# Residual addition of y moved from a TensorE identity product and ScalarE to VectorE, with later head statistics and an earlier reciprocal

## The diff under test

The product with the identity and ScalarE's write of y are replaced, for all tiles, by one VectorE operation (y from PSUM times its unit, plus x), which stands behind the peaks of the step. On TensorE, y takes six full column groups of the weights (the last one padded with zeros in place of a product over 64 rows), the low products of y come at once where no x follows, and the state-space projection and the pair products stand ahead of the transposes of x. On VectorE the statistics of the head come one operation later, their aggregation behind the rounding, and the reciprocal stands between the two factor products. On ScalarE the square of the decay comes later in the step. The tables of idle products have other entries (158 products in place of 195). Full diff:

```diff
@@ -237,9 +237,7 @@
                 broadcast(self.blocks(self.scale, j)[:, i * per_row:(i + 1) * per_row].unsqueeze(2), [P, per_row, QBLOCK]),
                 ALU.mult, ALU.mult)
         if j == 2:
-            last.then_inc(self.rounded, 1)
-            dve.wait_ge(self.rounded, 2 * j + 3)
-            last = nc.vector.tensor_copy(self.down[:, :, k:], self.down[:, :, k - self.again:k])
+            last = nc.vector.memset(self.down[:, :, k:], 0.0)
         last.then_inc(self.quantized, 1)
 
     def turn_rounds(self):
@@ -981,8 +979,7 @@
     HSIDE = -(-inter // P)
     HC = 2 * HSIDE
     whole = inter // P
-    rest = inter - whole * P
-    assert 2 * rest == P and HSIDE * P <= W
+    assert HSIDE * P <= W
     BANK = banks.shape[2]
     edge = inter - BANK
 
@@ -1088,10 +1085,14 @@
     scan_step, gated_ready, pair_done, pair_added = (
         sem("scan_step"), sem("gated_ready"), sem("pair_done"), sem("pair_added"))
 
-    PARTS_IDLE = {3: 8, 4: 4, 5: 3, 10: 4, 11: 3, 12: 2, 16: 16, 17: 8, 18: 10, 21: 8, 22: 20, 23: 16, 24: 12, 25: 9, 27: 5,
-                  35: 12, 36: 12, 37: 12}
-    GATE_IDLE = {1: 18, 2: 7, 3: 6}
-    NORM_IDLE = {}
+    VECTOR_ADDS = 38
+
+    def added_on_vector(n):
+
+        return n < VECTOR_ADDS
+
+    PARTS_IDLE = {3: 10, 5: 5, 6: 7, 17: 10, 25: 8, 26: 3, 35: 8, 36: 20, 37: 20}
+    GATE_IDLE = {1: 18, 2: 7, 3: 6, 20: 16, 21: 5, 22: 5, 23: 6, 24: 4}
 
     span = (-3, turns + Y_BEHIND - 1)
     CLEARED = 6
@@ -1260,6 +1261,11 @@
                                         start=j == 0, stop=j == len(passes) - 1)
             return last
 
+        def low_products(hT):
+            for c in range(HSIDE):
+                last = nc.tensor.matmul(y_ps, hT[:, c], downT_low[:, c], start=False, stop=c == HSIDE - 1)
+            last.then_inc(y_done, 1)
+
         def feed_forward(k):
             x, h = k - 2, k - Y_BEHIND
             if x == 0:
@@ -1275,10 +1281,14 @@
                 wait_some(pe, y_added, through(h - 1))
                 hT = hT_two[(through(h) - 1) % 2]
                 for o in range(2):
-                    for c in range(whole):
+                    for c in range(HSIDE):
                         nc.tensor.matmul(y_ps, hT[:, o * HSIDE + c], downT[:, c], start=o + c == 0, stop=False)
-                    nc.tensor.matmul(y_ps, hT[0:rest, o * HSIDE + whole], downT[0:rest, whole], start=False, stop=False)
-                nc.tensor.matmul(y_ps, ident_y, tile(h), start=False, stop=False)
+                if not added_on_vector(h):
+                    nc.tensor.matmul(y_ps, ident_y, tile(h), start=False, stop=False)
+                if not live(x):
+                    low_products(hT)
+            state_space_project(k - 1)
+            state_space_pair(k)
             idle_products(nc, zeros, idle_ps, PARTS_IDLE.get(x, 0))
             if live(x):
                 pe.wait_ge(parts_ready, 2 * slots_through(x))
@@ -1286,10 +1296,8 @@
                 wait_some(pe, xT_ready, through(x - 1))
                 wait_some(pe, s_normT_ready, heads_before(k))
                 transpose_x(x)
-            if live(h):
-                for c in range(whole):
-                    nc.tensor.matmul(y_ps, hT[:, c], downT_low[:, c], start=False, stop=False)
-                nc.tensor.matmul(y_ps, hT[0:rest, whole], downT_low[0:rest, whole], start=False, stop=True).then_inc(y_done, 1)
+            if live(h) and live(x):
+                low_products(hT)
             if live(x):
 
                 if x == 1:
@@ -1305,11 +1313,8 @@
                 project(x, upT, up_ps, 0, edge).then_inc(gate_done, 1)
                 project(x, upT, up_ps, edge, inter).then_inc(up_done, 1)
             else:
-                idle_products(nc, zeros, idle_ps, NORM_IDLE.get(x, 0))
                 state_space_transpose(k)
             state_space_bias(k)
-            state_space_project(k)
-            state_space_pair(k + 1)
 
         def state_space_pair(k):
             if k in PAIR_STEP:
@@ -1383,15 +1388,15 @@
                 act.wait_ge(xT_done, through(n))
                 wait_some(act, up_done, through(n - 2))
                 nc.scalar.activation(xT[:, p], xT_ps[:, 0:2 * DC], ACT.Identity).then_inc(xT_ready, 1)
-            n = k - Y_BEHIND
-            if live(n):
-                act.wait_ge(y_done, through(n))
-                nc.scalar.activation(tile(n), y_ps, ACT.Identity, scale=units[:, 2:3]).then_inc(y_added, 1)
             if slot_live(k - 1):
                 wait_some(act, rounded, slots_through(k - 2))
                 for i, (_, cols) in enumerate(slot_pieces(k - 1)):
                     act.wait_ge(t_ready, pieces_through(k - 2) + i + 1)
                     nc.scalar.activation(magic[:, cols], t_all[:, 1 - p, cols], ACT.Abs, scale=MAGIC).then_inc(magic_ready, 1)
+            n = k - Y_BEHIND
+            if live(n) and not added_on_vector(n):
+                act.wait_ge(y_done, through(n))
+                nc.scalar.activation(tile(n), y_ps, ACT.Identity, scale=units[:, 2:3]).then_inc(y_added, 1)
             state_space_projections(k)
             state_space_evict(k)
             if k + 3 < tiles:
@@ -1420,6 +1425,7 @@
                 wait_some(act, summed, slots_through(k - 1))
                 nc.scalar.activation(t_all[:, 1 - p, inter:W], tile(n), ACT.Identity, bias=shift[:, 1 - p:2 - p],
                                      scale=rstd[:, 1 - p:2 - p]).then_inc(norm_ready, 1)
+            state_space_taylor(k)
             state_space_logarithms(k)
             if k + 3 >= tiles:
                 row_sums(k + 3)
@@ -1486,6 +1492,9 @@
 
                 wait_some(act, gated_ready, u)
                 nc.scalar.activation(decay, soft, ACT.Exp, scale=a_neg[:], bias=decay_bias[:]).then_inc(decay_ready, 1)
+
+        def state_space_taylor(k):
+            if k in SOFT_STEP:
                 nc.scalar.activation(taylor, soft, ACT.Square, scale=square_scale[:], bias=square_bias[:]).then_inc(taylor_ready, 1)
 
         def state_space_evict(k):
@@ -1587,6 +1596,11 @@
                 wait_some(dve, split_ready, slots_through(k - 2))
                 nc.vector.tensor_reduce(scale[:, p, s], by_block(t[:, cols]), AX_X, ALU.max,
                                         apply_absolute_value=True).then_inc(peaks, 1)
+            n = k - Y_BEHIND
+            if live(n) and added_on_vector(n):
+                dve.wait_ge(y_done, through(n))
+                nc.vector.scalar_tensor_tensor(tile(n), y_ps, units[:, 2:3], tile(n),
+                                               ALU.mult, ALU.add).then_inc(y_added, 1)
             if k in SOFT_STEP:
                 u = SOFT_STEP.index(k)
                 dve.wait_ge(log_ready, u + 1)
@@ -1600,20 +1614,15 @@
             scan_inputs(k)
             scan(k)
             i = head_tile(k, 0)
-            if i is not None:
-                dve.wait_ge(y_added, i + 1)
-                wait_some(dve, s_stats, i)
-                nc.vector.bn_stats(s_bn[:], x_tile(i)).then_inc(s_bn_ready, 1)
             if late:
                 dve.wait_ge(magic_ready, pieces_through(k - 1))
                 wait_some(dve, rounded, slots_through(k - 2))
                 nc.vector.scalar_tensor_tensor(total[:, past], magic[:, past], MAGIC, before[:, past],
                                                ALU.max, ALU.add).then_inc(summed, 1)
             if i is not None:
-                dve.wait_ge(s_bn_ready, i + 1)
-                wait_some(dve, s_rstd_ready, i - 1)
-                wait_some(dve, s_norm_ready, i - 1)
-                nc.vector.bn_aggr(s_mv[:, i % 2], s_bn[:]).then_inc(s_stats, 1)
+                dve.wait_ge(y_added, i + 1)
+                wait_some(dve, s_stats, i)
+                nc.vector.bn_stats(s_bn[:], x_tile(i)).then_inc(s_bn_ready, 1)
             if k in PAIR_STEP:
                 j = PAIR_STEP.index(k)
                 dve.wait_ge(pair_done, j + 1)
@@ -1624,20 +1633,27 @@
                 wait_some(dve, parts_ready, 2 * slots_through(k - 2))
                 nc.vector.scalar_tensor_tensor(on_grid[:, past], magic[:, past], MAGIC, total[:, past], ALU.max,
                                                ALU.subtract).then_inc(rounded, 1)
+            if i is not None:
+                dve.wait_ge(s_bn_ready, i + 1)
+                wait_some(dve, s_rstd_ready, i - 1)
+                wait_some(dve, s_norm_ready, i - 1)
+                nc.vector.bn_aggr(s_mv[:, i % 2], s_bn[:]).then_inc(s_stats, 1)
             if late:
                 dve.wait_ge(rounded, slots_through(k - 1))
-                dve.wait_ge(split_ready, slots_through(k - 1))
                 wait_some(dve, xT_done, through(k - 3))
                 if live(k - 3 - H_BEHIND):
                     hT_wait(dve, k - 3 - H_BEHIND)
                 shape = [P, past_s.stop - past_s.start, QBLOCK // 2, 2]
-                for side, factor in ((0, high), (1, low)):
-                    nc.vector.tensor_tensor(by_pair(parts[:, r, side, past]), by_pair(on_grid[:, past]),
```

(7 more changed lines are left out.)

## The computation

```python
x = x + gated_linear_attention(layernorm(x))     # 256 features, state 128
x = x + ffn(layernorm(x))
x = x + selective_ssm(layernorm(x))              # conv of 4 taps, 16 states
x = x + ffn(layernorm(x))

def ffn(x):                                      # every operand in blocks of 16, FP4 (E2M1)
    gate = fp4_linear(x, w_gate)                 # 256 -> 704
    y = fp4_linear(x, w_up)                      # 256 -> 704
    return fp4_linear(silu(gate) * y, w_down)    # 704 -> 256

def fp4_quant_dequant(x):                        # before each product, on x and on w
    scale = max(max(abs(block)) / 6, 1e-12)
    return nearest_of_grid(block / scale) * scale
```

## Baseline

| | |
|---|---|
| time, median of 3 | 465.0 us (464.98 to 470.26) |
| the profiled execution's own time | 468.03 us |
| its span, slowest core | 466.2 us |
| spans of the 8 cores | 458.2 to 466.2 us |
| mean granted TensorE clock, slowest core | 0.886 of 2.4 GHz |
| busy: PE, PEld, DVE, ACT, POOL | 407.6, 268.2, 345.3, 247.7, 200.5 us |
| chain that ended last | PE 53%, ACT 2%, issue 2%, DVE 1%, DMA 1%, POOL 1% |
| of it, the identity product (line 1281) | 4% |
| of it, the idle products (line 318) | 4% |
| idle products | x195, 27.1 us, 289 ns each |
| ScalarE's write of y (line 1389) | x32, 15.2 us, 474 ns each |
| GpSimd's wait for the reciprocal (line 1206) | 89.6 us |

### Its profile

The page is one execution under the profiler, slowest core; times in us unless marked ns, Lnnn a source line. Parts: engine busy times, 40 slices in busy tenths (PEclk is TensorE's granted clock), DMA queues, the critical chain, the costliest instruction groups (busy, mean ns, idle before and its releaser), DMA issues.

```text
span 466.2 us, 9116 instructions; the slowest of 8 cores (458.2 to 466.2 us)
## 1 busy us (share of the span) xinstructions
PE 407.6 (87%) x3256; PEld 268.2 (58%) x3256; DVE 345.3 (74%) x669; ACT 247.7 (53%) x588; POOL 200.5 (43%) x308
## 2 busy tenths in 40 slices
PE   0847888898666999999999999887999999999976
PEld 0432655656554655577676766555666656666643
DVE  1189779787768797988679966836766988998840
ACT  2412235453368565775597466667557566664320
POOL 2332426343335574676646533633224425564210
PEclk9956778887555788999999999999999999999987
DMA  5860000000000011313211211310032323333322
GB/s 107 193 186 1 0 3 1 3 2 1 2 0 0 2 34 35 68 36 52 53 35 34 63 40 36 36 34 1 0 38 50 75 58 71 68 79 90 91 59 55
DMA packets 60815, 20.92 MB, mean 45 GB/s; under 512 B 53073, under 2 KB 60514, under 8 KB 60770
## 3 DMA queue, kind: packets, MB, share of 16 engines
q1 hardware_dynamic: 60770, 20.34, 20.9%
HBM read 5.64 MB, written 2.10 MB: 17 GB/s over the span
## 4 chain that ended last, share of the span: by engine, by line
PE 53%; ACT 2%; issue 2%; DVE 1%; DMA 1%; POOL 1%; SPq 0%; ACTq 0%; DVEq 0%
PE banks L1259 20%; PE banks L1279 8%; PE banks L1351 6%; PE banks L1281 4%; PE banks L318 4%; PE banks L1291 3%; PE banks L1280 3%; PE banks L1322 2%; PE banks L1253 1%; PE banks L1292 1%; PE banks L1333 1%; DMA f_hT<-f_parts 1%; ACT f_xT L1385 0%; ACT L1409 0%; SPq L1173 0%
## 5 line engine op out<-in xcount | busy, mean ns | idle before, releaser
L1206 POOL TENSOR_TENSOR f_t<-f_t,f_inverse 128x256 f32<-128x256 f32 (+1 forms) x64 | 64.3, 1022 | 89.8 <-DVE f_inverse L1640 89.6
L1259 PE MATMUL banks<-gateT,f_xT 128*128 128x192 f16 (+1 forms) x384 | 68.9, 327 | 5.1 <-ACT f_xT L1385 5.1
L1259 PE MATMUL banks<-upT,f_xT 128*128 128x512 f16 (+1 forms) x384 | 64.9, 321 | 0.0
L1610 DVE SCALAR_TENSOR_TENSOR f_total<-f_magic,f_t 128x960 f32<-128x960 f32 (+2 forms) x38 | 39.3, 1035 | 24.9 <-ACT f_magic L1394 24.8
L1259 PEld LDWEIGHTS banks<-gateT,f_xT 128*128 128x128 f16 x384 | 34.4, 101 | 31.4 <-ACT f_xT L1385 6.9
L1385 ACT ACTIVATE f_xT<-banks 128x512 f16<-128x512 f16 x32 | 19.0, 595 | 55.1 <-PE banks L1253 55.1
L1259 PEld LDWEIGHTS banks<-upT,f_xT 128*128 128x128 f16 x384 | 35.7, 101 | 15.8 <-issue 2.5
L1588 DVE TENSOR_REDUCE f_scale<-f_t 128x60 f32<-128x960 f32 (+2 forms) x38 | 37.6, 989 | 4.1 <-ACT f_t L1421 1.5
L1409 ACT ACTIVATE f_silu<-banks,units 128x704 f32<-128x704 f32 x32 | 27.1, 847 | 23.1 <-PE banks L1259 22.5
L1625 DVE SCALAR_TENSOR_TENSOR f_on_grid<-f_magic,f_total 128x960 f16<-128x960 f32 (+2 forms) x38 | 38.0, 1000 | 0.6
L1394 ACT ACTIVATE f_magic<-f_t 128x256 f32<-128x256 f32 (+1 forms) x64 | 35.4, 593 | 1.2 <-POOL f_t L1206 1.2
(11 more groups left out here) (201 smaller groups left out, 877.7 us busy)
## 6 DMA issues: line engine op xcount, KB each, us to landing
x_res<-L_attn_a_x SPq DMA_DIRECT2D x4, 512.0 KB, 9.8
out<-x_res SPq DMA_DIRECT2D x8, 256.0 KB, 2.2
w_rows<-L_ffn_w_down SPq DMA_DIRECT2D x1, 704.0 KB, 13.6
w_rows<-L_ffn_w_gate SPq DMA_DIRECT2D x1, 640.0 KB, 10.8
w_rows<-L_ffn_w_up SPq DMA_DIRECT2D x1, 640.0 KB, 11.2
f_hT<-f_parts SPq DMA_TRANSPOSE x32, 2.7
w_magic<-f_parts SPq DMA_TRANSPOSE x32, 2.8
w_qkg<-L_attn_a_Wq SPq DMA_DIRECT2D x1, 128.0 KB, 3.8
```

The source lines that it names most:

```text
L1206: nc.gpsimd.tensor_tensor(t, t, broadcast(inverse[:, blocks].unsqueeze(2), [P, blocks.stop - blocks.start, QBLOCK]), ALU.mult).then_inc(t_ ...
L1259: last = nc.tensor.matmul(out[:, first:end], xT[:, n % 2, c], w[:, side, wc, first:end], start=j == 0, stop=j == len(passes) - 1)
L1610: nc.vector.scalar_tensor_tensor(total[:, past], magic[:, past], MAGIC, before[:, past], ALU.max, ALU.add).then_inc(summed, 1)
```

## Measured

The kernel now needs 6.7% less time.

The changed kernel took 436.25 us against 466.85 us for the kernel before, run beside it: ratio 0.9328, 95% interval 0.9252 to 0.9403. In a second comparison (last experiment) the ratio was 0.9254 (0.9212 to 0.9296). The forecast was 456 us, within 448 to 466. Ratios and means over cores leave out the executions in which one die stood at a lower clock and took longer; medians in us are of all.

The account below looks back on a forecast made before the run. TensorE was taken to set the pace in both passes, the second becoming VectorE-bound after the change. Gains of 5 us (first pass), 2 us (second) and 2 us (between) gave 465 - 9 = 456 us, range 448 to 466.

Parts of the forecast that it names:

- the identity product: TensorE, both passes: removing the f32 product with x sheds 23.0 us, 0.72 us per tile; ceiling about 18.6 us.
- the addition: VectorE, both passes: adding x to y costs some 0.43 us a tile, 13.8 us for 32 tiles.
- TensorE busy 20.00 of 20 us: Stretches from 205, 245 and 365 us: matmuls fill TensorE at full clock, so it sets the pace.
- The idle products: Between the passes: y no longer waits for idle products, gaining 2 us.
- First pass: First feed-forward pass, step about 9 us: gain of 0.4 us a step over 12 steps, 5 us.
- Second pass: Second feed-forward pass: becomes bound by VectorE, gaining 0.1 to 0.2 us in each of 13 steps, 2 us together.
- step of 7.4 us: Second pass from 365 us: a step holds 6.8 us of VectorE work, 7.2 us with the addition.
- The rival of the forecast: First pass: VectorE waits in order for y, losing 1 us in 12 steps, 477 us; slower by over 2%: 0.07.

Follow-up runs that it names:

- last experiment: The whole change run again against the kernel before, on the second chip: 434.74 us against 468.31, ratio 0.9254.

## Afterwards

### Why the forecast was wrong

The forecast: the time falls from 465 to 456 us, since TensorE sheds the identity product and VectorE takes on the addition. The direction held; the measured 436 us lies far outside 448 to 466, and the gain, 30.6 us, was three times the 9 us given. In what follows a step is the time from one copy of the transposed x by ScalarE to the next one, and the turn is the long step between the two passes (35.2 us before, 31.2 after).

**The main cause of the outcome.** Three parts of the change on TensorE that have nothing to do with the addition are enough for most of it: the last column group of y filled up from 64 to 128 rows, the new places of the idle products behind the turn between the passes, and the low products of y ahead of the idle ones at the end. The kernel before with only these three took 439.5 us against 468.3, that is 28.8 of the 33.6 us that the whole change gave on the same chip (434.7 us). With everything changed except the addition the kernel took 431.1 us against 460.6 on another chip, and its cores had the same mean span, 425.3 us, as cores of the whole change at like clock. So the move that the forecast was about adds nothing measurable beside the rest.

**The step that failed first: the list of what the change removes.** The forecast priced one item of TensorE's products, the identity product. Of the six full column groups in place of five and a half it said nothing, so it put them at nothing without a reason. The trace of before shows 96 weight loads of 64 rows with 20.7 us of idle ahead of them, 0.22 us each, more than the identity product by its starts (0.54 us a tile, 17 us for 32 tiles; the 23.0 us that the forecast used are records that overlap). Filling the groups alone gave 12.3 us (448.3 against 460.6 us).

**Why it was overlooked.** I took "TensorE busy 20.00 of 20 us" as a TensorE without gaps. It had three gaps of 0.21 us in each step; the matmul records overlap one another and cover them. Only the weight-load records, and the distance from one product's start to the next one's, show them. The Trainium skill, "Perfetto Trace Analysis", section "Identifying the Most-Contended Engine", says that the busy share of matmuls is no good measure of how near TensorE is to its peak, since pipelined instructions look smaller in the trace, and names among others the busy share of the weight loads instead. The trace agrees that it is no good measure, though here it looked too full: the matmul share was 20.00 of 20 us with these gaps in it. The share of the weight loads over the whole kernel, 58% before and 60% after, did not point at them either.

**The idle products.** The forecast gave 2 us for them, between the passes, for a y that no longer waits for them. The five steps behind the turn went from 46.4 to 38.0 us. In one of them twenty idle products, 2.36 us, stood ahead of the transposes of x; ScalarE's order put the magic values behind the transposed x, and VectorE waited 3.53 us for them. In the step ahead of it TensorE had stood almost without work for 2.7 us, and the granted clock then fell to 0.50 for some 3 us; the new tables put sixteen idle products there, the clock stayed at 1.00, and by estimate 1.8 us of that step's 2.75 us of gain are clock. So the new places gain in two ways: idle products left the path, and they filled a wait. With the old tables put back into the changed kernel the five steps took 44.4 us, and the kernel about 5 us more (429.9 against 425.3 us, cores of like clock). At the end, 7.3 us shorter, the forecast had nothing: three times idle products stood between the high and the low products of a y on which the store waited.

**First pass: 0.4 us a step was forecast, 0.94 us measured.** Read from starts, 0.54 us of it are the identity product up to the next product, and 0.40 us the two 64-row gaps ahead of it; each of the two items taken alone shortened the step by 0.5 us (8.38 us with full groups alone, 8.37 with the addition alone moved). The third gap, in the low products, does not show, as TensorE now waits 0.31 us for the copied x there. On VectorE the addition took 479 ns (0.43 us was estimated), and VectorE waited some 0.7 us a step for y, but within a step that TensorE sets.

**Second pass: right in kind, and the size in part by luck.** A bound by VectorE and 2 us of gain were forecast, 0.1 to 0.2 us in each of 13 steps; the last ten steps gained 2.6 us, with VectorE busy 19.56 of 20 us from 365 to 385 us, but it was 0.4 us in each of the last seven (6.92 to 6.52 us) and next to nothing in the three ahead of them. The forecast's step of 7.4 us came from counting matmuls in a window, 365 to 385 us, in which the steps took 8.1 to 8.8 us, and the steady ones behind it take 6.92; the distance of two copies of x is the sound measure. The bound has a second part: with the reciprocal last in VectorE's order the steady step stood at 6.74 us in three kernels that shed different work of TensorE (full groups alone, the addition alone moved, the three TensorE parts), set by the way from the reciprocal over GpSimd and ScalarE back to VectorE's sum. With the new orders it was 6.52 us, and 6.41 with the identity kept. That the reciprocal's new place opened these last 0.2 us is read from the traces; no run moved it alone.

**The addition is worth different sums in different company.** Moved alone in the kernel before, it gave 18.3 us (450.0 against 468.3, ratio 0.9602); beside the other parts, nothing measurable. Alone it also spares ScalarE the wait for y ahead of the magic values, and gives 3.6 us at the turn and 3.8 us at the end, part of which is clock (0.50 of full lasted some 3.4 us there, 6.8 us before). Beside the others TensorE has already been relieved, the new order of ScalarE already has the magic values ahead of y, and VectorE pays: 6.52 us a second-pass step against 6.41 with the identity kept, and 31.2 us at the turn against 29.7. The forecast's 9 us was neither: half of what the move gives alone, and too much for what it gives last. The kernel with the three TensorE parts and the whole change lie 4.8 us apart on the same chip (439.5 and 434.7 us); how much of that is VectorE's and ScalarE's order and how much the place of the state-space products was not taken apart.

**The rival of the forecast,** 477 us because VectorE waits in order for y, did not come. The waits are there, 19.4 us in 13 places, the longest 7.5 us at the turn, but in the steady steps of the first pass VectorE waited 0.7 us for y where before it had waited 1.3 us for the x that ScalarE wrote, and the step followed TensorE.

### What to carry to other kernels

List every item of a diff that touches the bounding engine and price each from starts of neighbouring instructions, not from busy shares or equal column counts: here the item without a comment in the forecast, a zero padding, was worth 2.5% alone. Look at the weight-load rows of TensorE for "issue" idle before trusting a full matmul column. Filler products (the idle products here) belong behind the work that another engine waits for and in the waits of TensorE itself, and their places have to be looked at again whenever the order changes. Compare runs of different chips by cores of like granted clock, or by stages.

### What the runs showed of the hardware

A weight load of 64 rows behind a product over 128 rows left TensorE's loads idle for 0.21 us, where loads of 128 rows behind products of 128 rows ran on without it (twelve products of 256 columns in 1.31 us, 0.11 us each, against 1.71 us with two of 64 rows among them). The Trainium skill, "TensorE: Matmul & The Clock Gate", section "LDWEIGHTS (loading the stationary operand)", says that a load's time goes by its columns and not its rows; the records nearly agree on the load itself (92 to 93 ns for 64 rows, 98 to 101 ns for 128), but the idle ahead of a load of 64 rows is more than twice that. What in the array makes the difference no run here shows.

The granted clock fell after a short lack of work near the end of the kernel before:

```profile
447.00:449.30 2.30, 2.30 (x19) 1.58 (x18) 1.34 (x4) 0.00 (x0) 0.85 (x1) 1.00 0.18 38
449.30:451.50 2.20, 0.05 (x1) 0.00 (x0) 0.75 (x1) 1.26 (x2) 0.85 (x2) 0.96 0.75 161
451.50:458.00 6.50, 6.43 (x25) 3.51 (x26) 1.99 (x4) 0.00 (x0) 0.00 (x0) 0.50 0.40 96
```

After 2.2 us with 0.05 us of matmul the clock was 0.50 (1.2 GHz) for 6.5 us, though TensorE was busy for 6.43 of them: the five products of a group took 1.25 us, and 0.71 us at full clock, and twelve idle products 2.65 us in place of 1.49. In the changed kernel, with twenty idle products behind the low products, the windows up to 432 us show 1.00:

```profile
425.00:432.00 7.00, 5.37 (x47) 4.13 (x45) 1.46 (x4) 0.00 (x0) 0.00 (x0) 1.00 0.27 56
```

So a share of the 7.3 us at the end is clock. An estimate from the trace of before: from the first product of a y to its low products, with twelve idle ones between, it is 458.31 - 451.57 = 6.74 us at the lower clock and 448.42 - 444.66 = 3.76 us at the higher, which leaves some 3 us for the clock. The fall behind the turn, where 0.27 us of work in 2.70 us stood ahead of it, is the same in kind and cost some 1.8 us.
